# A gated scan with a quantized projection on one core: four transposes dealt out among the four matmuls of y

### What does this kernel compute?

```
x  : (4, 2048, 512) f32
xn = layernorm(x)                                  # over the last axis, eps 1e-5
z  = sigmoid(xn @ Wz.T + bz)                       # (4, 2048, 512)
h~ = xn @ Wh.T + bh
h  : h_t = (1 - z_t + 1e-8) * h_{t-1} + z_t * h~_t # a scan along the 2048 tokens
y  = dequant(fp8(xn) @ fp8(kernel)) + bias         # bf16
out = x + h + y
```

### What does the change do?

In steps 1 to 62 the function that transposes hy of the step before and the function that computes y become one. It issues transpose 0, matmul 0 of y, transpose 1, matmul 1, and so on. All waits of both stand ahead of the first transpose. The signal that the tile is turned back is given by the fourth transpose, which is now the last instruction but one of the eight; the signal that y is done stays with the fourth matmul. Nothing is added or taken away.

```diff
+            def project_y_and_turn_back(s, eb, slot):
+                before = (eb - 1) % EB
+                pe.wait_ge(hy_ready, s)
+                if later(s - 2):
+                    pe.wait_ge(out_ready, s - 2)
+                pe.wait_ge(y_ready, s)
+                for t in range(TT):
+                    turned = pe.transpose(po[:, before % 2, t], hy[:, before % 2, t * P:(t + 1) * P], ident[:])
+                    last = pe.matmul(py[:], kq[:, eb, t], x_q[:, slot, :, t], start=(t == 0), stop=(t == KB - 1))
+                turned.then_inc(turned_back, 1)
+                last.then_inc(py_done, 1)
...
                     project_lo(ph[:, eb % 2], 1, eb, slot).then_inc(ph_done, 1)
-                    if later(s):
-                        turn_back(s - 1, (eb - 1) % 4)
-                        pe.wait_ge(y_ready, s)
-                    else:
+                    if not later(s):
                         turn_w(1)
                         pe.wait_ge(cols_ready, 1)
                     if not later(g):
                         pe.wait_ge(kq_ready, eb + 1)
                     if eb == 0:
                         pe.wait_ge(q_turned[slot], turns * 16)
-                    project_y(eb, slot)
+                    if later(s):
+                        project_y_and_turn_back(s, eb, slot)
+                    else:
+                        project_y(eb, slot)
```

### What does the profiler show before the change?

One profiled execution on the slowest core, in us unless ns is written; L12 is line 12 of the kernel. 1 busy time (PEld: TensorE's weight loads), 2 busy tenths in 40 slices (PEclk: granted clock), 3 DMA queues, 4 the chain that ended last, 5 costly groups with the idle time before them and its releaser, 6 DMA issues.

```text
span 462.1 us, 7846 instructions
## 1 busy us (share of the span) xinstructions
PE 433.3 (94%) x2112; PEld 215.6 (47%) x2112; DVE 389.3 (84%) x763; ACT 251.9 (55%) x414; POOL 180.4 (39%) x344
## 2 busy tenths in 40 slices
PE   0877799899999999999999999999999999999995
PEld 0633344345454545444544454545454445445543
DVE  4999988999898888878898888878898988887555
ACT  5966237655555655555555655556555656554231
POOL 3476514443444334424444334334434334341110
PEclk9989799999999999999999999999999999999998
DMA  7980242296457392826557382826557382727122
GB/s 256 208 264 3 46 91 92 46 246 131 127 141 180 108 212 91 147 105 156 141 139 180 114 204 91 165 97 150 135 146 173 120 199 91 138 91 132 37 83 70
DMA packets 120496, 61.75 MB, mean 134 GB/s; under 512 B 100993, under 2 KB 103561, under 8 KB 120457
## 3 DMA queue, kind: packets, MB, share of 16 engines
q1 hardware_dynamic: 120168, 61.36, 51.9%
q10 hardware_dynamic: 288, 0.00, 0.0%
HBM read 19.40 MB, written 16.78 MB: 78 GB/s over the span
## 4 chain that ended last, share of the span: by engine, by line
PE 79%; DVE 1%; ACT 1%; issue 0%; DVEq 0%; ACTq 0%
PE py L834 11%; PE pz L822 11%; PE pz L823 11%; PE pz L829 10%; PE ph L823 10%; PE ph L829 10%; PE ph L822 10%; PE po L859 5%; DVE h L719 0%; ACT n_hi L461 0%; ACT n_bf L464 0%; DVE hy L724 0%; DVE b L715 0%; DVE hy L792 0%; ACT y_bf L537 0%
## 5 line engine op out<-in xcount | busy, mean ns | idle before, releaser
L516 ACT ACTIVATE z<-pz,cols,unscale 128x512 f32<-128x512 f32 x64 | 49.7, 777 | 97.1 <-PE pz L829 97.0
L822 PE MATMUL pz<-x_hi,w_hi 128*128 128x512 f16 x256 | 99.9, 390 | 2.6 <-DVE w_lo L581 2.6
L823 PE MATMUL pz<-x_hi,w_lo 128*128 128x512 f16 x256 | 99.7, 389 | 0.0
L823 PE MATMUL ph<-x_hi,w_lo 128*128 128x512 f16 (+1 forms) x260 | 97.4, 376 | 0.0
L822 PE MATMUL ph<-x_hi,w_hi 128*128 128x512 f16 (+1 forms) x260 | 97.4, 376 | 0.0
L451 ACT ACTIVATE xn<-x_ring,shift,rstd 128x512 f32<-128x512 f32 x64 | 52.0, 812 | 82.4 <-POOL shift L400 82.4
L779 DVE TENSOR_TENSOR_SCAN h<-a,h_last,b 128x512 f32<-128x512 f32 x63 | 80.8, 1283 | 13.9 <-POOL a L428 13.5
L428 POOL TENSOR_SCALAR a<-one_minus_z 128x512 f32<-128x512 f32 x64 | 40.0, 626 | 129.4 <-ACT one_minus_z L524 126.0
L762 DVE SCALAR_TENSOR_TENSOR b<-ph,bh_scaled,z 128x512 f32<-128x512 f32 x63 | 47.2, 749 | 37.8 <-PE ph L829 26.7
L834 PE MATMUL py<-x_q,kq 128*128 128x512 bf16 x256 | 67.1, 385 | 0.0
L829 PE MATMUL pz<-x_lo,w_hi 128*128 128x512 f16 x256 | 65.8, 380 | 1.3 <-DMA x_lo<-n_lo 1.3
(11 more groups left out here) (70 smaller groups left out, 497.9 us busy)
## 6 DMA issues: line engine op xcount, KB each, us to landing
out_dram<-out_sb SPq DMA_DIRECT2D x15, 1024.0 KB, 4.3
x_ring<-in_L_attn_x_dram SPq DMA_DIRECT2D x14, 1024.0 KB, 5.8
x_ring<-in_L_attn_x_dram SPq DMA_DIRECT2D x5, 256.0 KB, 5.4
w_natural<-in_L_attn_Wz_dram SPq DMA_DIRECT2D x4, 256.0 KB, 5.5
w_natural<-in_L_attn_Wh_dram SPq DMA_DIRECT2D x4, 256.0 KB, 5.7
x_ring<-in_L_attn_x_dram SPq DMA_DIRECT2D x1, 768.0 KB, 5.2
out_dram<-out_sb SPq DMA_DIRECT2D x3, 256.0 KB, 2.3
kern<-in_L_ffn_kernel_dram SPq DMA_DIRECT2D x1, 512.0 KB, 6.6
```

The source lines that it names most:

```text
L516: nc.scalar.activation(z[:, eb % 2], flat(pz[:]), ACT.Sigmoid, scale=unscale[:, 0, eb:eb + 1], bias=cols[:, eb:eb + 1]).then_inc(z_ready, 1)
L822: pe.matmul(dst, w_hi[:, w, kb, cut], x_hi[:, slot, tiles, kb], start=(kb == 0), stop=False)
L823: pe.matmul(dst, w_lo[:, w, kb, cut], x_hi[:, slot, tiles, kb], start=False, stop=False)
```

### What were the times without the change?

| before | us |
|---|---|
| median of 3 runs (lowest to highest) | 463.33 (463.2 to 463.55) |
| span of the profiled execution | 462.1 |
| TensorE matmuls busy | 433.3 (94%) |
| TensorE weight loads busy | 215.6 (47%) |
| VectorE busy | 389.3 (84%) |
| ScalarE busy | 251.9 (55%) |
| GpSimd busy | 180.4 (39%) |

### What happened to the run time?

The kernel needs nearly the same time, 0.21% more.

The kernel after takes 464.72 us (median of 18 runs, 464.24 to 465.19), the kernel before 463.55 us in the same comparison (18 runs, 463.07 to 464.99). The ratio is 1.0021, with a 95% interval of 1.0013 to 1.0028: slower, by 0.6 to 1.3 us.

A forecast was written before the change was run, and what follows sets the result against it. The prediction took TensorE to bound the kernel: the eight instructions still take about 1.30 us, VectorE has room and the 2.5 us wait for hy stays. Sum: no change, 463.2 us, range 455 to 465.2.

The forecast's parts named there:

- TensorE's eight instructions take as long in either order: Between a step's first transpose and the next pz, four transposes and four matmuls of y still take about 1.30 us.
- The faster side: In the transposes, the f32 load sets the 110 ns; 4 x 62 lose 44 ns each, 10.9 us; chance 0.27.
- The slower side as forecast: On TensorE, turns between f32 and bf16 cost 5 ns at six more turns in 62 steps, 1.9 us; chance 0.13.
- The signal comes 0.65 us later, and VectorE has room for it: The turned-back signal comes three matmuls of y later, 0.65 us; VectorE, idle 0.0 us before adding x, has room.

### Why the forecast of no change was wrong, and where it held

The kernel became 0.21% slower (interval 0.13% to 0.28%, 463.55 to 464.72 us), because VectorE waits for a signal that the new order gives 0.64 us later, in the few steps in which its other work doesn't cover the delay: 0.42 us at the end and 0.28 us in the start, read from the traces. The time forecast was 463.2 us, no change; the range, 455 to 465.2 us, holds the result.

- **TensorE's eight instructions take as long in either order: held.** The forecast took a transpose's 110 ns for its own streaming time and expected 1.30 us in any order. In the trace after they take 1.30 us (202.42 to 203.72), and a step 6.48 us in both kernels. With the alternating order in steps 8 to 55 alone the kernel took 463.90 us beside 463.59 us, ratio 1.0008 (0.9999 to 1.0017), no change that the interval can tell. That the 110 ns are streaming fits this but isn't shown by it: behind each transpose stands another weight load in either order.
- **The faster side, that the f32 load of hy sets the 110 ns: refuted.** After the change each load of hy has a matmul of 215 ns to hide behind, and yet y follows a transpose after 0.11 us, as before, and the eight take no less. The Trainium skill, in "TensorE: Matmul & The Clock Gate", section "Weight-path perf modes — Fast Weight Load (FWL) and DoubleRow", says that f32 weights get no fast load. The load rows agree, 142 against 98 ns, but the spacing is the same with and without a matmul to hide the load of hy, so that load doesn't set it.
- **The slower side as forecast, a few ns at each change between f32 and bf16: wrong mechanism.** The steady step didn't grow, with a turn at each of its eight instructions, and with the order of two transposes, a matmul, two transposes and three matmuls the kernel took 463.77 us beside 463.59 us, ratio 1.0002 (0.9994 to 1.0011).
- **"The signal comes 0.65 us later, and VectorE has room for it": this step failed.** The size was right: in step 62 the last transpose starts 0.33 us before the next pz (449.84, 450.17), in the kernel before 0.97 us (449.78, and 448.81 worked out from four transposes of 0.27 us within 0.60 us from 448.48), a delay of 0.64 us. The room was not there in all steps. The forecast read it from an idle time of 0.0 us, that of all of VectorE's additions of x between 60 and 440 us. An idle time of zero says that nothing was waited for; it doesn't say by how much. Most steps compute statistics between b (VectorE's input to the scan) and the addition, 0.6 us that hide the delay. Steps 57 to 62 have none left: the addition stood directly behind b, and with a delay of 0.64 us it moved by 0.42 us (from 0.66 to 1.08 us behind the start of b), so the room was 0.22 us.
- **Where the wait reaches the end.** In steps 57 to 61 it costs nothing, since TensorE comes to the next transposes only later (hy is finished at 446.64, they start at 448.87). In step 62 the chain is addition, scan, hy (the finished tile that TensorE transposes), and the last step's transposes, which start 0.85 us behind the start of hy before and after: from the last step's first matmul to the end the time grew from 12.36 to 12.78 us. With step 62 alone alternated the kernel took 464.45 us beside 463.59 us, ratio 1.0015 (1.0006 to 1.0024), with the same 0.33 us wait and the same 12.78 us.
- **What else the forecast left out: the waits ahead of the transposes.** In step 4 y waits for the transfer of its quantized input. The transposes used to fill that time; now they stand behind the wait too, the signal comes too late even for the statistics to cover, and VectorE is late through the start: from the first matmul on x_lo (the low f16 part of the input) in step 4 to the transposes of step 7 it takes 24.07 us in place of 23.79 us. With steps 1 to 7 alone alternated this stretch took 24.06 us; the kernel's time of 464.18 us, ratio 1.0009 (1.0000 to 1.0018), doesn't by itself tell that from nothing. TensorE, too, is late in step 4, but that alone does nothing: in the order two, one, two, three its next pz was as late, VectorE didn't wait, and the stretch took 23.80 us.

The two delays are 0.42 + 0.28 = 0.70 us, in the interval of 0.6 to 1.3 us that the timed runs give, at its lower end. What the timed medians show above it, 0.47 us of 1.17, is not explained by a row and stays open; the interval, 0.7 us wide, neither needs a further cost nor leaves one out.

### What carries over to other kernels?

Before a signal is moved to a later place, look at the consumer step by step, first and last steps above all: the room is the time from the signal to the consumer's start, not the idle time of a group, and the steps whose filler work has run out have the least. When two pieces of work are interleaved, the waits of both hold up both, and the first piece's last result comes late by nearly all of the second; putting the piece that someone waits for in front, as in the order two, one, two, three, kept the time of the kernel before. On TensorE itself the interleaving here gained nothing, as the eight instructions took 1.30 us in either order.

### What did the runs show that was not expected?

Steps 8 to 55 are a loop of three rounds of 16 steps. A stall of VectorE ahead of b in the first step of a round (steps 24 and 40) varies between executions. The timeline of VectorE, first of the kernel before, then of the kernel after, then of the kernel with steps 1 to 7 alone alternated, whose loop has the code of before:

```profile
204.18 0.75 DVE L762 SCALAR_TENSOR_TENSOR b<-ph,bh_scaled,z 128x512 f32<-128x512 f32 x1 [2.48 <-issue]
```

```profile
204.44 0.75 DVE L762 SCALAR_TENSOR_TENSOR b<-ph,bh_scaled,z 128x512 f32<-128x512 f32 x1 [2.62 <-issue]
```

```profile
204.90 0.75 DVE L762 SCALAR_TENSOR_TENSOR b<-ph,bh_scaled,z 128x512 f32<-128x512 f32 x1 [2.73 <-issue]
```

With 2.48 us the step behind it kept its 6.48 us, with 2.62 us it took 6.51 us and with 2.73 us 6.64 us, as the transposes there wait for hy. In the profiled execution of the kernel after two such steps add 0.21 us to the span. They are not laid to the change, since loops with the code of before show late steps as well: 0.16 us with steps 1 to 7 alone alternated, and with step 62 alone two steps of 6.71 and 6.61 us, although both stalls there are of 2.48 us. So the stall is not the only thing that makes a step late; what did it there is open.
